# A wait for every sixth gather in a graph network: GpSimd pauses in the kept gathers of the attention layers

## The chip, the core and the metric

The kernel runs on one core of one Trainium2 chip. The metric is the device time of one execution in microseconds. The core has five engines with a queue of instructions each: TensorE (PE), VectorE (DVE), ScalarE (ACT), GpSimd (POOL) and SyncE (SP), which only issues DMAs here. Sixteen DMA engines move the data.

## What is computed

Four graph layers run one after another over 6250 nodes of 128 features and 100000 edges, sorted by destination. Each is followed by a residual sum and a layer norm: an attention network of two layers (L0), a graph convolution (L1), relational attention with eight heads (L2), and a gated unit (L3). The change concerns L0 alone. Cut to what matters:

```python
def _gat_conv(h, src, dst, W, a_src, a_dst, bias):
    g = h @ W
    s = (g * a_src).sum(-1)
    d = (g * a_dst).sum(-1)
    e = jax.nn.leaky_relu(s[src] + d[dst], NEG_SLOPE)
    m = jax.ops.segment_max(e, dst, num_segments=N)
    ...
    ex = jnp.exp(e - m[dst])
    z = jax.ops.segment_sum(ex, dst, num_segments=N)
    alpha = ex / z[dst]
    out = jax.ops.segment_sum(g[src] * alpha[:, None], dst, num_segments=N)
    return out + bias

h = x @ W_node + b_node
for l in range(L):
    h = _gat_conv(h, src_sl, dst_sl, lyr_W[l], att_src[l], att_dst[l], lyr_bias[l])
```

`src_sl` and `dst_sl` are the edges with a loop at every node. Each of the two layers needs the row of the source node of every edge, `g[src]`.

## The kernel before, in words

The edges are cut into 196 groups of 512, four tiles of 128 edges each. The rows of the source nodes come by indirect DMAs that GpSimd issues: one gather brings 128 rows of 128 float32 values (64 KB) into one tile of a group. `gather_group` (line 253) issues the four of a group, each raising the group's landing semaphore by 16.

In the attention layers the gathered rows are kept, that is, written back to a DRAM tensor `edge_v` in the order of the edges, so that they can be loaded in large pieces when they are weighted and summed. `keep_gathers` (line 258) runs on GpSimd: group j goes into slot j mod 7 of the SBUF tile `stash`, and from the eighth group on it waits until the slot's earlier group has been stored. `keep_store` (line 267) runs on SyncE: it waits until the four gathers of a group have landed and issues the store, 256 KB. So up to 28 gathers may be out at once.

A layer needs 196 groups of kept rows, and they are spread over stages, each a block that ends when all engines have ended. The constants `KEPT_FIRST`, `KEPT_PREP` and `KEPT` say which group falls where. Layer 0 gathers from the input `in_x`, layer 1 from the table `gat_tab`.

| stage | kept gathers, layer 0 | kept gathers, layer 1 |
|---|---|---|
| first stage (own code, line 398, not `keep_gathers`) | 48 | none |
| preparation (line 639) | 96 | none |
| logits (`gat_logits`, line 1035) | 316 | 304 |
| softmax (`segment_softmax`, line 1234) | 44 | 40 |
| sums (`gat_sums`, line 1535) | 280 | 440 |

What else a stage does: in the preparation tables are built, and SyncE stores the last of them after its stores of kept rows. In a logits stage VectorE, ScalarE and TensorE make one-hot tiles from `lo_rows`, loaded by ScalarE's queue, and pick the two scores of every edge; they need no gathered row. The softmax stage is a chain of scans on VectorE. In a sums stage SyncE loads the groups of `edge_v` back into `e_values` (`bring`, line 1539), VectorE weights them (lines 1566 to 1568), TensorE sums them. There SyncE's queue is in this order: before the store of the j-th group of the stage it issues loads up to the smaller of 3j+4 and first+j-2, `first` being the number of the stage's first group:

```python
for j in range(live):
    while c < min(3 * j + LOADED, first + j - 2):
        bring(c)
        c += 1
    keep_store(sp, first + j, j // KEEP, j % KEEP, k_land, k_st)
```

`gather_group` is also called by the first stage and by the convolution, the relational attention and the gated unit, which have their own loops and waits.

Of the kernel before, what the change touches and what calls it, by code (L numbers as in the profile page):

```python
# [37 lines left out]
GT = 4  # L38
# [14 lines left out]
KEEP = 7  # L53
WSLOTS = 16
WCOLS = D + 3
EARLY = 5
KEPT_FIRST = 12
KEPT_PREP = 36
KEPT = ((KEPT_PREP, 115, 126), (0, 76, 86))
SLOPE = 0.2  # L60
# [28 lines left out]
def build(nc, A, out):  # L89
    top = ExitStack()  # L90
    with top:
        def sb(stack, name, shape, dt=F32):
            return stack.enter_context(nc.sbuf_tensor(name, shape, dt))
# [6 lines left out]
        def sem(stack, name):  # L100
            s = stack.enter_context(nc.semaphore(name))
            used.append(s)
            return s
# [23 lines left out]
        src_g = sb(top, "src_g", [P, TILES], I32)  # L127
# [112 lines left out]
        before = sb(top, "vt_before", [TP, TC], I32)  # L240
# [9 lines left out]
        def keep_sems(st, name):  # L250
            return ([top.enter_context(nc.semaphore(f"{name}_landed{k}")) for k in range(KEEP)], [sem(st, f"{name}_kept{k}") for k in range(KEEP)])

        def gather_group(pool, rows, tab, edges, s_land):

            for t in range(GT):
                pool.indirect_dma_start(rows[:, t, :], None, tab[:, :], bass.IndirectOffsetOnAxis(ap=edges[:, t:t + 1], axis=0)).then_inc(s_land, 16)  # L256

        def keep_gathers(pool, tab, first, n, s_land, s_st):

            for j in range(n):  # L260
                r, k = j // KEEP, j % KEEP
                if r > 0:
                    pool.wait_ge(s_st[k], r * 16)
                pool.sem_inc(s_turn, 1)
                gather_group(pool, stash[:, k, :, :], tab, src_g[:, (first + j) * GT:(first + j + 1) * GT], s_land[k])

        def keep_store(sp, g, r, k, s_land, s_st):
            sp.wait_ge(s_land[k], r * (16 * GT) + 16 * GT)
# [2 lines left out]
        def keep_rows(sp, first, n, s_land, s_st):  # L271

            for j in range(n):
                keep_store(sp, first + j, j // KEEP, j % KEEP, s_land, s_st)
            for k in range(min(n, KEEP)):
                sp.wait_ge(s_st[k], ((n - 1 - k) // KEEP + 1) * 16)

        gat = ExitStack()
        stash = sb(gat, "stash", [P, KEEP, GT, D])

        with phase() as st:
# [43 lines left out]
            s_tz = sem(st, "p_table_inputs_cleared")  # L325
            early = sb(st, "p_early_edges", [P, KEPT_FIRST, GT], I32)
            k_idx = [sem(st, f"p_early_edges_in{g}") for g in range(KEPT_FIRST)]
            k_land, k_st = keep_sems(st, "p")
            with nc.Block() as block:
                @block.sync  # L330
                def _(sp):

                    def kept(g):
                        keep_store(sp, g, g // KEEP, g % KEEP, k_land, k_st)

                    def edges_of(g):
                        with nc.allow_non_contiguous_dma(reason="edge numbers across partitions"):
                            sp.dma_start(early[:, g, :], A["src"][g * GE:(g + 1) * GE].rearrange("(t p) -> p t", p=P)).then_inc(k_idx[g], 16)
# [17 lines left out]
                    sp.dma_start(grow[:, :, :], edge_rows[:, :].rearrange("(c p) e -> p c e", c=2)).then_inc(s_dl, 16)  # L356
                    for g in range(EARLY, KEPT_FIRST):
                        edges_of(g)
# [3 lines left out]
                    sp.dma_start(lo_rows[:, :].rearrange("(c p) e -> p c e", c=2), lo[:, :, :]).then_inc(s_x, 16)  # L362
                    for g in range(KEEP, KEPT_FIRST):
                        kept(g)
                    for k in range(KEEP):
                        sp.wait_ge(k_st[k], ((KEPT_FIRST - 1 - k) // KEEP + 1) * 16)
                    sp.wait_ge(s_x, 16)
# [18 lines left out]
                @block.gpsimd  # L386
                def _(pool):
                    g = nc.gpsimd
                    g.iota(giota[:, :], pattern=[[HALF_G, 2]], base=0, channel_multiplier=1).then_inc(s_cp, 1)
                    g.iota(viota[:, :], pattern=[[P, VC]], base=0, channel_multiplier=1).then_inc(s_cp, 1)  # L390
                    g.iota(iota_i[:, :], pattern=[[1, P]], base=0, channel_multiplier=0).then_inc(s_cp, 1)
                    g.memset(ident[:, :], 0.0).then_inc(s_cp, 1)
                    pool.wait_ge(s_cp, 4)
                    g.affine_select(out=ident[:, :], in_=ident[:, :], compare_op=ALU.not_equal, fill=1.0,
                                    base=0, pattern=[[-1, P]], channel_multiplier=1).then_inc(s_cp, 1)

                    def gather_early(g):
                        pool.wait_ge(k_idx[g], 16)
                        if g >= KEEP:
                            pool.wait_ge(k_st[g % KEEP], g // KEEP * 16)  # L400
                        pool.sem_inc(s_turn, 1)
                        gather_group(pool, stash[:, g % KEEP, :, :], A["x"], early[:, g, :], k_land[g % KEEP])

                    for g in range(EARLY):
                        gather_early(g)
                    pool.wait_ge(s_gv, 1)
                    for c in range(VC):
                        pool.indirect_dma_start(er[:, c, :, :].rearrange("p a e -> p (a e)"), None, edge_rows[:, :],
                                                bass.IndirectOffsetOnAxis(ap=gvi[:, c:c + 1], axis=0)).then_inc(s_er, 16)
                    for g in range(EARLY, KEPT_FIRST):  # L410
                        gather_early(g)
# [125 lines left out]
        with phase() as st:  # L537
# [68 lines left out]
            with nc.Block() as block:  # L606
                @block.sync
                def _(sp):
# [3 lines left out]
                    def bring_x():  # L612
                        sp.dma_start(x_n[:, 0:(BLOCKS - 1) * D].rearrange("p (b d) -> p b d", d=D),
                                     A["x"][0:(BLOCKS - 1) * P, :].rearrange("(b p) d -> p b d", p=P)).then_inc(s_x, 16)
                        sp.dma_start(x_n[0:N - (BLOCKS - 1) * P, (BLOCKS - 1) * D:BLOCKS * D],
                                     A["x"][(BLOCKS - 1) * P:N, :]).then_inc(s_x, 16)

                    bring_x()
                    keep_rows(sp, KEPT_FIRST, KEPT_PREP - KEPT_FIRST, k_land, k_st)
                    sp.wait_ge(s_bk, 1)  # L620
# [11 lines left out]
                @block.gpsimd  # L632
                def _(pool):
                    g = nc.gpsimd
                    g.iota(tcol_i[:, :], pattern=[[1, TC]], base=0, channel_multiplier=TC).then_inc(s_io, 1)
                    g.iota(viota_i, pattern=[[1, VT]], base=0, channel_multiplier=0).then_inc(s_io, 1)
                    g.iota(vch_i[:, :], pattern=[[VR, RC]], base=0, channel_multiplier=1).then_inc(s_io, 1)
                    g.iota(pid_i[:, :], pattern=[[0, 2]], base=0, channel_multiplier=1).then_inc(s_io, 1)
                    keep_gathers(pool, A["x"], KEPT_FIRST, KEPT_PREP - KEPT_FIRST, k_land, k_st)

# [310 lines left out]
        def gather_rows(pool, rows, tab, s_row, s_used):  # L951

            for g in range(GROUPS):
                k = g % SLOTS
                if g >= SLOTS:
                    n = pool.value_load(done_row[0:1, g - SLOTS:g - SLOTS + 1], min_val=1, max_val=V)
                    pool.wait_ge(s_used, n + RING)
                pool.sem_inc(s_turn, 1)
                gather_group(pool, rows[:, k, :, :], tab, src_g[:, g * GT:(g + 1) * GT], s_row[k])
# [34 lines left out]
        def gat_logits(l):  # L994
# [5 lines left out]
            with phase() as st:  # L1000
# [27 lines left out]
                with nc.Block() as block:  # L1028
                    @block.gpsimd
                    def _(pool):  # L1030
                        nc.gpsimd.iota(pid_i[:, :], pattern=[[0, 1]], base=0, channel_multiplier=1).then_inc(s_pid, 1)
                        pool.wait_ge(s_pid, 1)
                        nc.gpsimd.tensor_copy(pid[:, :], pid_i[:, :]).then_inc(s_pid, 1)
                        pool.wait_ge(s_pid, 2)
                        keep_gathers(pool, gat_src(l), first, last - first, k_land, k_st)
# [128 lines left out]
        def segment_softmax(name, x, heads, last_max=None, aside=None, kept=None):  # L1164
# [12 lines left out]
            with phase() as st:  # L1177
# [31 lines left out]
                with nc.Block() as block:  # L1209
# [19 lines left out]
                    @block.gpsimd  # L1229
                    def _(pool):  # L1230
                        if aside is not None:
                            aside(pool, st)
                        if kept is not None:
                            keep_gathers(pool, kept[0], kept[1], kept[2] - kept[1], k_land, k_st)
# [1561 lines left out]
```

## Time and profile before

| | |
|---|---|
| three runs, us | 6002.7, 6010.06, 6011.24 |
| median, us | 6010.06 |
| the profiled execution's own time, us | 6007.97 |
| its span in the profile, us | 6006.2 |
| busy share of the span: PE, DVE, ACT, POOL | 59%, 60%, 26%, 69% |

The span runs from the first instruction of the profiled execution to its last; its own time has 1.8 us around that. Busy shares are averages over stages with different limits. The two attention layers take the first 2.2 ms or so. A gather shows twice in a trace: as an instruction of GpSimd (DMA_INDIRECT, the time in which GpSimd writes it out), and by its landing, told from the start of that instruction to the update of the semaphore.

### The profile page before, as it was taken

The numbers are of one execution on the slowest core, as the hardware profiler recorded it, in microseconds if no ns is written. First come the engines' busy times: TensorE is split into PE (matmuls) and PEld (weight loads), VectorE is DVE, ScalarE is ACT, GpSimd is POOL, SyncE is SP. The second block draws the span as 40 slices with busy tenths as digits, with TensorE's granted clock in tenths as the row PEclk, the third lists the DMA queues.
The fourth block names the chain that finished last, engine by engine and source line by source line (L and its number), as shares of the span: only waits on it lengthen the run. The fifth ranks groups of instructions, "written<-read, shape, count | busy, mean of one in ns | idle before, by whom it ended". The sixth has DMA issues, their size and how long they took to land. (4 is left out here: it accounts for less than half of the span.)

```text
span 6006.2 us, 104124 instructions
## 1 busy us (share of the span) xinstructions
PE 3537.5 (59%) x29332; PEld 2948.6 (49%) x29332; DVE 3584.3 (60%) x10985; ACT 1537.3 (26%) x3920; POOL 4169.1 (69%) x4416
## 2 busy tenths in 40 slices
PE   4666255566364443444554799999975863333446
PEld 2555255455353333334454577777754752333434
DVE  4499477699573234444454688888878952222335
ACT  0377001377100011000000455555540140000004
POOL 6677777377777746777776577777776447777772
PEclk8655599655596556666666899999987986666668
DMA  5588477488585544566672466666654722222211
GB/s 163 158 242 243 144 247 239 131 241 243 160 248 174 154 121 130 166 177 179 188 200 61 135 207 206 207 207 206 207 148 118 205 82 53 53 53 53 53 53 36
DMA packets 564729, 944.25 MB, mean 157 GB/s; under 512 B 122022, under 2 KB 226111, under 8 KB 563599
## 3 DMA queue, kind: packets, MB, share of 16 engines
q1 hardware_dynamic: 263779, 403.40, 20.8%
q0 software_dynamic: 140576, 316.92, 20.8%
q10 hardware_dynamic: 159840, 217.27, 11.9%
q8 instruction: 279, 4.57, 0.3%
q14 instruction: 255, 2.09, 0.1%
HBM read 703.64 MB, written 235.53 MB: 156 GB/s over the span
## 5 line engine op out<-in xcount | busy, mean ns | idle before, releaser
L256 POOL DMA_INDIRECT s_rows<-rel_tab,src_v x832 | 809.8, 973 | 272.2 <-issue 244.7
L256 POOL DMA_INDIRECT stash<-gat_tab,src_g x784 | 778.5, 993 | 251.6 <-issue 238.0
L256 POOL DMA_INDIRECT gcn_rows<-gcn_tab,src_g x784 | 749.9, 957 | 249.1 <-issue 233.5
L256 POOL DMA_INDIRECT ggn_rows<-ggn_tab,src_g x784 | 744.9, 950 | 247.9 <-issue 241.2
L256 POOL DMA_INDIRECT stash<-in_x,src_g x736 | 735.9, 1000 | 236.7 <-issue 223.2
L1597 PE MATMUL e_psb<-tmp,e_oh 128*128 x3328 | 540.6, 323 | 536.2 <-DVE e_oh L1568 450.6
L1597 PEld LDWEIGHTS e_psb<-tmp,e_oh 128*128 128x128 f32 x3328 | 484.9, 227 | 592.2 <-issue 592.1
L2117 PE MATMUL gcn_pso<-gcn_rows,gcn_oh 128*128 x1952 | 412.9, 382 | 530.7 <-SPq L965 516.6
L1944 PE MATMUL ggn_pso<-ggn_rows,ggn_oh 128*128 x1952 | 377.0, 374 | 587.2 <-SPq L965 575.6
L1160 PE MATMUL g_psc<-g_parts,g_oh 128*128 128x52 bf16 x9408 | 474.3, 221 | 319.1 <-DVE g_oh L1079 272.1
L1944 PEld LDWEIGHTS ggn_pso<-ggn_rows,ggn_oh 128*128 128x128 f32 x1952 | 354.8, 278 | 610.0 <-issue 607.1
L2117 PEld LDWEIGHTS gcn_pso<-gcn_rows,gcn_oh 128*128 128x128 f32 x1952 | 362.4, 279 | 546.9 <-issue 545.6
L1160 PEld LDWEIGHTS g_psc<-g_parts,g_oh 128*128 128x128 bf16 x9408 | 425.3, 120 | 368.6 <-DVE g_oh L1079 320.4
L1869 DVE TENSOR_TENSOR acc<-acc,ggn_pso 128x128 f32 x244 | 70.0, 287 | 714.2 <-PE ggn_pso L1944 711.6
L2057 DVE TENSOR_TENSOR acc<-acc,gcn_pso 128x128 f32 x244 | 69.2, 284 | 549.9 <-PE gcn_pso L2117 548.4
L1566 DVE COPY tmp<-gx 128x12 f32<-128x12 f32 x392 | 84.9, 217 | 445.9 <-DMA e_values<-edge_v 366.7
L1052 ACT ACTIVATE acc<-g_lo_rows,g_neg_pid 128x512 f32<-128x512 bf16 x392 | 283.0, 722 | 209.3 <-DVE g_oh L1079 196.1
L1568 DVE TENSOR_TENSOR e_oh<-iota,drel_v 128x512 f32<-128x512 f32 x416 | 284.1, 684 | 17.6 <-PE e_psb L1597 17.6
L2592 ACT ACTIVATE s_hm<-s_psr,tm_v 128x128 f32<-128x128 f32 x832 | 237.8, 369 | 172.6 <-PE s_psr L2527 172.6
L2049 DVE TENSOR_SCALAR gcn_oh<-iota,dst_tab,w_tab 128x128 f32<-128x128 f32 x976 | 276.6, 363 | 0.0
L1610 ACT ACTIVATE acc<-e_psb 128x128 f32<-128x128 f32 x98 | 27.2, 278 | 948.6 <-PE e_psb L1597 948.6
L1567 DVE TENSOR_TENSOR tmp<-e_values,gx 128x512 f32<-128x512 f32 x392 | 268.8, 686 | 0.0
(503 smaller groups left out, 8131.3 us busy)
## 6 DMA issues: line engine op xcount, KB each, us to landing
edge_v<-stash SPq DMA_DIRECT2D x392, 256.0 KB, 2.3
g_lo_rows<-lo_rows ACTq DMA_DIRECT2D x392, 256.0 KB
e_values<-edge_v SPq DMA_DIRECT2D x392, 256.0 KB
oh_dram<-tmp ACTq DMA_DIRECT2D x208, 256.0 KB, 5.3
s_oh<-oh_dram SPq DMA_DIRECT2D x208, 256.0 KB
edge_v<-acc SPq DMA_DIRECT2D x208, 256.0 KB
r_values<-edge_v SPq DMA_DIRECT2D x208, 256.0 KB, 3.0
tmp<-drel_rows ACTq DMA_DIRECT2D x208, 128.0 KB
```

Source lines behind the costliest of these rows:

```text
L256: pool.indirect_dma_start(rows[:, t, :], None, tab[:, :], bass.IndirectOffsetOnAxis(ap=edges[:, t:t + 1], axis=0)).then_inc(s_land, 16)
L1052: nc.scalar.activation(sq[:, k % 2, :], trow[:, k, GE:2 * GE], ACT.Square, bias=neg_pid[:, :]).then_inc(s_sq, 1)
L1160: m = nc.tensor.matmul(ps_c[k % 2][:, a * GT + t, 0:NBP], oh[:, k, a * GE + t * P:a * GE + (t + 1) * P], part[:, a, n, :], start=(n == 0), ...
L1566: v.tensor_copy(wv4[:, k, :, D:WCOLS], w.rearrange("p h t -> p t h"))
L1567: v.tensor_tensor(wv4[:, k, :, 0:D], vr[:, k % LOADED, :, :], w[:, 0, :].unsqueeze(2).to_broadcast([P, GT, D]), ALU.mult)
L1568: v.tensor_tensor(oh[:, k % RING, :, :], iota[:, :].unsqueeze(1).to_broadcast([P, GT, P]), drel_v[:, bass.ds(n * GT, GT)].unsqueeze(2).to_ ...
L1597: nc.tensor.matmul(ps_b[:, bass.ds(bank, 1), 0:WCOLS].rearrange("p o d -> p (o d)"), oh[:, k, t, :], wv[:, bass.ds(slot, 1), :].rearrange( ...
L1869: v_.tensor_tensor(ab, ab, ps_o[k % 2][:, 0:D], ALU.add).then_inc(s_acc, 1)
L1944: m = nc.tensor.matmul(ps_o[k % 2][:, 0:D], oh[:, k % 2, t, :], rows[:, bass.ds(slots[k], 1), t, :].rearrange("p o d -> p (o d)"), start=( ...
L2049: i = v.tensor_scalar(oh[:, k % 2, t, :], iota[:, :], dst_tab[:, col_], w_tab[:, col_], ALU.is_equal, ALU.mult)
L2117: m = mm(ps_o[k % 2][:, 0:D], oh[:, k % 2, t, :], rows[:, bass.ds(slots[k], 1), t, :].rearrange("p o d -> p (o d)"), start=(t == 0), stop= ...
L2592: m = f(hm[:, h, t, :], ps_r[h][:, t, D:2 * D], ACT.Copy, scale=tm_v[:, bass.ds(n * GT + t, 1)])
```

## The change

`gather_group` takes a function that it calls ahead of each of the four gathers. `keep_gathers` gives it `pause`, which counts the gathers of this call (i is the number of the one issued last) and after every sixth waits on GpSimd until that one has landed. The value is that of gather i on the semaphore of its slot: 64 for every earlier group in the slot, and 16 for each gather of its own group up to it. As a group has four gathers, the wait falls ahead of a group or in its middle. Other callers of `gather_group` give no function and are as before.

```diff
+RUN = 6
...
-        def gather_group(pool, rows, tab, edges, s_land):
+        def gather_group(pool, rows, tab, edges, s_land, before=None):
 
             for t in range(GT):
+                if before is not None:
+                    before(t)
                 pool.indirect_dma_start(rows[:, t, :], None, tab[:, :], bass.IndirectOffsetOnAxis(ap=edges[:, t:t + 1], axis=0)).then_inc(s_land, 16)
...
                 if r > 0:
                     pool.wait_ge(s_st[k], r * 16)
+                def pause(t):
+                    i = j * GT + t - 1
+                    if i > 0 and (i + 1) % RUN == 0:
+                        pool.wait_ge(s_land[i // GT % KEEP], (i // GT // KEEP) * (16 * GT) + (i % GT + 1) * 16)
+
                 pool.sem_inc(s_turn, 1)
-                gather_group(pool, stash[:, k, :, :], tab, src_g[:, (first + j) * GT:(first + j + 1) * GT], s_land[k])
+                gather_group(pool, stash[:, k, :, :], tab, src_g[:, (first + j) * GT:(first + j + 1) * GT], s_land[k], pause)
```

GpSimd's instructions at the start of the preparation stage before: `w_kept0` is the semaphore of the stores from slot 0, "x28" stands for 28 gathers in a row.

```order
L638 IOTA vt_pid_i 128x2
L256 DMA stash<-in_x,src_g 128x128 x28
L256 DMA stash<-in_x,src_g 128x128 [waits w_kept0]
L256 DMA stash<-in_x,src_g 128x128 x3
L256 DMA stash<-in_x,src_g 128x128 [waits w_kept1]
```

The same place after the change; `w_landed1` is the semaphore of the gathers into slot 1.

```order
L646 IOTA vt_pid_i 128x2
L259 DMA stash<-in_x,src_g 128x128 x6
L259 DMA stash<-in_x,src_g 128x128 [waits w_landed1]
L259 DMA stash<-in_x,src_g 128x128 x5
L259 DMA stash<-in_x,src_g 128x128 [waits w_landed2]
L259 DMA stash<-in_x,src_g 128x128 x5
L259 DMA stash<-in_x,src_g 128x128 [waits w_landed4]
L259 DMA stash<-in_x,src_g 128x128 x5
L259 DMA stash<-in_x,src_g 128x128 [waits w_landed5]
L259 DMA stash<-in_x,src_g 128x128 x3
L259 DMA stash<-in_x,src_g 128x128 [waits w_kept0]
```

No gather has moved; four waits for a landing stand among the first 28 gathers, where there was none.

At the start of the first sums stage GpSimd's instructions after the change are these, some rows into it (`e0_` are this stage's semaphores):

```order
L259 DMA stash<-in_x,src_g 128x128 [waits e0_landed5]
L259 DMA stash<-in_x,src_g 128x128 x3
L259 DMA stash<-in_x,src_g 128x128 [waits e0_kept0]
L259 DMA stash<-in_x,src_g 128x128
L259 DMA stash<-in_x,src_g 128x128 [waits e0_landed0]
L259 DMA stash<-in_x,src_g 128x128
L259 DMA stash<-in_x,src_g 128x128 [waits e0_kept1]
L259 DMA stash<-in_x,src_g 128x128 x3
L259 DMA stash<-in_x,src_g 128x128 [waits e0_kept2,e0_landed1]
```

The waits for a slot's store are where they were; the waits for a landing stand between them, in the middle of a group (`e0_landed0`) or ahead of one, together with the other (`e0_kept2,e0_landed1`).

## Rows read from the trace of the kernel before

**Rows 1.** The page: busy us of each engine, share of the span, instructions.
```profile
PE 3537.5 (59%) x29332; PEld 2948.6 (49%) x29332; DVE 3584.3 (60%) x10985; ACT 1537.3 (26%) x3920; POOL 4169.1 (69%) x4416
```

**Rows 2.** The page's groups, kept gathers: busy, mean ns | idle before, its causes.
```profile
L256 POOL DMA_INDIRECT stash<-gat_tab,src_g x784 | 778.5, 993 | 251.6 <-issue 238.0
...
L256 POOL DMA_INDIRECT stash<-in_x,src_g x736 | 735.9, 1000 | 236.7 <-issue 223.2
```

**Rows 3.** Windows: length; busy PE, PEld, DVE, ACT, POOL (x instructions); PEclk, DMA share, GB/s.
```profile
234.80:616.00 381.20, 237.01 (x4704) 212.60 (x4704) 378.14 (x988) 264.53 (x392) 290.23 (x299) 0.50 0.81 239
616.00:637.10 21.10, 0.00 (x0) 0.00 (x0) 0.00 (x0) 0.00 (x0) 16.06 (x17) 0.50 0.33 103
709.00:1081.50 372.50, 216.17 (x1536) 195.91 (x1536) 254.70 (x578) 27.72 (x134) 287.25 (x280) 0.92 0.76 234
...
1613.00:1830.00 217.00, 133.85 (x932) 122.63 (x933) 157.49 (x359) 10.62 (x52) 167.64 (x163) 0.91 0.79 243
1830.00:2187.10 357.10, 149.41 (x607) 128.64 (x605) 100.08 (x221) 16.87 (x81) 272.71 (x278) 0.53 0.51 156
```

**Rows 4.** Timeline of POOL, first logits' end: start, duration, what [idle before <-releaser].
```profile
636.12 0.94 POOL L256 DMA_INDIRECT stash<-in_x,src_g  x1 [0.30 <-issue]
643.44 0.94 POOL L256 DMA_INDIRECT stash<-in_x,src_g  x1 [6.37 <-POOLq L111]
```

**Rows 5.** Timeline of DVE: its first instruction behind each stage's end.
```profile
233.79 0.22 DVE L1121 CAST g_parts<-dcol 128x52 bf16<-128x52 f32 x1 [51.27 <-PEq L111]
...
642.81 0.24 DVE L1281 MEMSET g_sm_first<- 1x224 f32 x1 [26.92 <-PEq L111]
...
708.58 0.17 DVE L1571 MEMSET e_zero<- 128x131 f32 x1 [32.63 <-PEq L111]
...
1551.86 0.24 DVE L1281 MEMSET g_sm_first<- 1x224 f32 x1 [12.89 <-PEq L111]
...
1612.35 0.17 DVE L1571 MEMSET e_zero<- 128x131 f32 x1 [27.69 <-PEq L111]
```

**Rows 6.** Waits of the whole span: us in total, times, longest.
```profile
DVE tmp L1566 <- DMA e_values<-edge_v: 366.7, 129, 6.0
```

**Rows 7.** DMA issues at 93:219, 643.4:703, 709:1081.5, 1613:1830, 1830:2187.1: median us to landing.
```profile
stash<-in_x,src_g POOLq DMA_INDIRECT x96, 2.6
...
stash<-in_x,src_g POOLq DMA_INDIRECT x44, 2.5
...
stash<-in_x,src_g POOLq DMA_INDIRECT x280, 3.9
...
stash<-gat_tab,src_g POOLq DMA_INDIRECT x163, 3.8
...
stash<-gat_tab,src_g POOLq DMA_INDIRECT x278, 2.7
```

**Rows 8.** The tile `stash`, POOL alone, 709:1085.
```profile
DMA to landing us min/median/max: 2.4/3.9/5.5
```

**Rows 9.** Timelines of POOL and SP: a group's fourth gather and its store, twice.
```profile
289.65 0.94 POOL L256 DMA_INDIRECT stash<-in_x,src_g  x1 [0.31 <-issue]
294.29 0.32 SPq L269 DMA_DIRECT2D edge_v<-stash  x1
...
1335.59 0.94 POOL L256 DMA_INDIRECT stash<-gat_tab,src_g  x1 [0.30 <-issue]
1340.02 0.32 SPq L269 DMA_DIRECT2D edge_v<-stash  x1
```

**Rows 10.** Timelines of DVE and POOL: indirect DMAs that wait for an engine.
```profile
44.99 0.17 DVE L444 CAST gvi<-gv 128x2 int32<-128x2 f32 x1
45.43 0.94 POOL L408 DMA_INDIRECT tmp<-edge_rows,gvi  x1 [16.44 <-DVE gvi L444]
...
234.78 0.97 POOL L256 DMA_INDIRECT stash<-in_x,src_g  x1 [0.82 <-ACT g_neg_pid L1041]
```

**Rows 11.** DMA queue of ScalarE, 234.8:616: packets, MB, share of 16 engines.
```profile
q10 hardware_dynamic: 28224, 51.39, 42.3%
```

## The prediction

> **What bounds the kernel now.** I began with the page's busy times: GpSimd (POOL) is the busiest engine, 4169.1 us or 69% of the span [rows 1]. The groups of GpSimd's instructions come next: the kept gathers, the only ones that the change touches, are 736 from `in_x` and 784 from `gat_tab`, of 1000 and 993 ns each, and the idle time before them is almost all "issue", the 0.30 us between one gather and the next [rows 2]. So GpSimd hardly ever waits for data there: it sends a gather every (735.9 + 236.7)/736 = 1.3 us.
>
> Whether that matters is read by stage. In the first logits stage VectorE works 378 of 381 us and then stops, while GpSimd sends 17 more gathers in 21 us in which no other engine does anything [rows 3]. Its last gather takes 0.94 us with 0.30 us of issue ahead, and the next waits only for the block's own end, 6.37 us [rows 4]. So 1.25 us is the step in quiet. VectorE's idle time shows the same at every stage's end: 51.27, 26.92, 32.63, 12.89 and 27.69 us behind the block end, in the order preparation, first logits, first softmax, second logits, second softmax [rows 5]. Other work runs inside those gaps too (SyncE's last tables after the preparation), but it all comes after GpSimd's last gather. In the two sums stages the gathers run to the end (280 in 372.5 us, then 163 and 278 [rows 3]), and VectorE's waits for `e_values`, 366.7 us over both [rows 6], hang on them by the code: SyncE loads three groups per group that landed and stands in line behind each landing. So from the preparation to the end of the second sums stage GpSimd's stream of gathers sets the time; in the closest case, the second logits stage, VectorE is ready some 6 us before (12.89 less a block end of 6.4).
>
> **The change part by part.** Nothing is removed or moved; a wait is added ahead of the 7th, 13th, ... gather of each call of `keep_gathers`. With n gathers that is the whole part of (n-1)/6: 15 of 96 in the preparation, 52 of 316 and 50 of 304 in the logits stages, 7 of 44 and 6 of 40 in the softmax stages, 46 of 280 and 73 of 440 in the sums stages, 249 in all. The last gathers of a stage have none behind them. The arithmetic on the semaphore adds no instruction of its own; the wait rides on the gather.
>
> *Price of one wait.* Without it the next gather starts one step after the sixth: 1.25 us in quiet, 381.2/299 = 1.27 in the logits stages, 372.5/280 = 1.33 in the first sums stage, 217.0/163 = 1.33 and 357.1/278 = 1.28 in the second [rows 3]. With it, it starts when the sixth has landed and GpSimd has woken. Queued behind it are only later gathers; who waits for those is SyncE's store of each group, then SyncE's loads, then VectorE.
>
> *Landing.* Counted from the start of the gather, the medians are 2.6 us in the preparation, 2.5 in the softmax stages, 3.9 in the first sums stage, and in the second 3.8 while the DMA engines move 243 GB/s and 2.7 after that at 156 [rows 3, 7]; the least of the 280 in the first sums stage is 2.4 [rows 8]. The logits stages have no landing rows. There I take SyncE's store, which starts when the fourth gather of a group has landed: 289.65 to 294.29 and 1335.59 to 1340.02, so 4.64 and 4.43 us [rows 9]; I use 4.5 as it stands now.
>
> *Waking.* No gather here waits for a gather. The nearest row is the indirect DMA that waits for VectorE's `gvi`: that ends at 45.16, the DMA starts at 45.43, so 0.27 us [rows 10]. The far end is 0.82 us, a first gather behind GpSimd's own cast at the start of a block [rows 10]. I take 0.27, as it is the same kind of instruction waiting for another engine in mid-block.
>
> *Less crowding.* The pauses thin the traffic, so landings get shorter. From the second sums stage, 1.1 us for 87 GB/s is 0.0126 us per GB/s. In the logits stages the broadcast loads on their own queue take 42.3% of the DMA engines' time [rows 11], of 81% in all [rows 3]; gathers and stores, the other half, fall to about 0.72 of their rate, so 239 GB/s fall to some 210 and the landing to 4.1 us; in the sums stages, where loads are tied to gathers, some 190 GB/s and 3.1 us. These are estimates from the rows.
>
> *The sum.*
> - Preparation: 15 x (2.6 + 0.27 - 1.25) = 24 us.
> - First logits: 4.1 + 0.27 - 1.27 = 3.1 per wait. Six gathers then take 7.65 + 3.1 = 10.75 us, so 35 waits fall in VectorE's 381 us and 17 after it, in quiet, at 2.5 + 0.27 - 1.25 = 1.52: 108 + 26 = 134 us.
> - Second logits, taken alike: 35 x 3.1 + 15 x 1.52 = 131 us.
> - Softmax: 13 x 1.52 = 20 us. VectorE's part ends well before, so all of it counts.
> - First sums: 46 x (3.1 + 0.27 - 1.33) = 94 us.
> - Second sums: 27 x 2.04 while crowded, 46 x (2.65 + 0.27 - 1.28) after: 55 + 75 = 130 us.
>
> Together 533 us. The profiled execution took 6007.97 us, for a span of 6006.2 and 1.8 us around it; that is 2.1 us under the median of the three runs (6010.06). 6008 + 533 = **6541 us**, about 9% slower. Nothing behind the second sums stage is touched, so its 3.8 ms are costed at nothing; no cover is needed as no instruction there changes.
>
> *Bounds.* Below: every landing 2.4 us, 249 x 1.42 = 354 us; and if the pauses also gave back all that these gathers take above 0.94 us, (1000 - 940) x 736 + (993 - 940) x 784 ns = 86 us [rows 2], 268 us are left: 6276. Above: no landing gets shorter, 146 + 143 in the logits stages (34 waits each at 3.5 us, the rest at 1.52), 131 and 152 in the sums, 24 and 20: 616 us, 6624. A wake-up of 0.82 us adds 249 x 0.55 = 137 us to either.
>
> The Trainium skill ("DMA: Bandwidth & Descriptors", Anatomy of one DMA — SWDGE (gpsimd) path) fits a GpSimd DMA as about 2.0 us fixed plus bytes/436e3. For these 64 KB that is 2.15 us; put in the place of all landings it would give 249 x (2.15 + 0.27 - 1.25) = 291 us, or 6299. The least landing of the first sums stage, 2.4 us, and the medians from 2.5 up speak against it here, and the rows decide.
>
> **The rivals.**
> - *Full relief.* Once GpSimd pauses, every landing is as short as in the softmax stages: 249 x 1.52 = 378 us, 6386. For it: landings follow the traffic (3.8 against 2.7 us). Against it: half of the traffic in the logits stages is the broadcast loads of `lo_rows` [rows 11], which VectorE and ScalarE keep asking for, pauses or not. The Trainium skill (same page, Latency and other measured facts) says that a lighter HBM load makes the fixed cost smaller, because the receipt of the write dominates it; 3.8 against 2.7 us agrees in direction. Chance 0.20.
> - *No relief, or slow waking.* A burst of six after a pause meets the same crowd, or GpSimd wakes late: 6624, to 6678 with the forecast's landings and a wake-up of 0.82. Chance 0.22.
> - *The other side: gathers that get cheaper.* If the lengthened gathers come from too many in flight, the pauses would give back up to 86 us, 5922. It decides from the point where a wait costs under 86/249 = 0.35 us, that is, where the sixth has landed 1.33 us after its start. For it speaks that the mean gather takes 60 and 53 ns more than one in quiet. Against it: the least landing is 2.4 us, and the last gather of the first logits stage takes 0.94 us at the end of 316 sent without a pause [rows 4]. Chance 0.02.
> - *The change does not act.* If the count waited for were already there, nothing would change: 6008. The count is that of the sixth gather on its own semaphore, sixteen per gather, and none is behind it in flight. Chance 0.02.
>
> **How the numbers follow.** The forecast has 0.54, full relief 0.20, no relief 0.22, the two others 0.02 each. What tells from no change is 0.2%, 12 us. All cases but the last two lie hundreds of us above that: faster 0.02, same 0.02, slower 0.96. The range goes down to full relief and up past no relief: 6380 to 6680 us. It leaves out the far ends that need two extremes at once.
>
> **What would show it.** Right: 249 kept gathers whose idle time is ended by a landing instead of "issue", 1.5 to 2 us each in softmax and preparation, around 3 in the logits stages; stage ends later by 24, 134, 20 for both softmax stages, 94, 131 and 130 us; VectorE idle at the logits' ends for some 160 and 145 us instead of 27 and 13; nothing new after the second sums stage. Wrong: landings of the sixth under 2 us, a stage that ends as before, or a step between unpaused gathers that falls below 1.25 us.

## The result and the profile after

The change makes the kernel slower by a tenth: 6629.34 us (median of 8 runs, 6619.14 to 6636.93) against 6010.5 us, ratio 1.1032 with a 95% interval of 1.102 to 1.1045. That is 618.8 us more; forecast were 533, and 6541 us in a range of 6380 to 6680. The profiled execution has a span of 6632.7 us.

The page's groups of the kept gathers, after (to be read beside [rows 2]):

```profile
L259 POOL DMA_INDIRECT stash<-gat_tab,src_g x784 | 787.7, 1005 | 562.1 <-DMA stash<-gat_tab,src_g 349.4
...
L259 POOL DMA_INDIRECT stash<-in_x,src_g x736 | 738.3, 1003 | 543.9 <-DMA stash<-in_x,src_g 343.6
```

The gathers themselves take 9.2 and 2.4 us more. What grew is the idle time before them, and its cause is new: a landing of a gather. GpSimd's waits over the whole span (us in total, times, longest) count them:

```profile
POOL stash L259 <- issue: 399.7, 1311, 0.4
POOL stash L259 <- DMA stash<-gat_tab,src_g: 349.4, 129, 4.7
POOL stash L259 <- DMA stash<-in_x,src_g: 343.6, 120, 5.9
```

129 + 120 = 249 waits, 693.0 us. Issue before a gather fell from 475.5 us in the kernel before to 399.7, as the waits took its place 249 times, so 617 us are left, nearly all of the 626.5 us by which the two spans differ.

The windows by stage after, columns as in [rows 3]; the first two make up the first logits stage, then the first sums stage, the second logits stage in two, the second sums stage in two, and all that follows:

```profile
262.40:636.80 374.40, 236.27 (x4704) 212.83 (x4704) 371.71 (x988) 264.39 (x392) 205.65 (x205) 0.50 0.71 210
636.80:805.80 169.00, 0.00 (x0) 0.00 (x0) 0.03 (x1) 0.00 (x0) 105.60 (x112) 0.50 0.28 86
889.50:1389.70 500.20, 294.24 (x1538) 266.52 (x1539) 255.36 (x579) 27.53 (x133) 285.40 (x280) 0.71 0.56 175
1464.40:1838.60 374.20, 236.06 (x4704) 212.73 (x4704) 371.21 (x988) 264.56 (x392) 206.95 (x205) 0.50 0.72 210
1838.60:1989.00 150.40, 0.00 (x0) 0.00 (x0) 0.04 (x1) 0.00 (x0) 94.26 (x100) 0.50 0.28 87
2066.10:2338.00 271.90, 172.63 (x896) 156.68 (x896) 148.00 (x337) 10.05 (x49) 153.56 (x150) 0.72 0.59 182
2338.00:2813.50 475.50, 163.79 (x650) 141.66 (x648) 110.53 (x243) 17.49 (x84) 289.98 (x290) 0.52 0.40 124
2813.50:6632.70 3819.20, 2384.85 (x16024) 1940.57 (x16022) 2157.07 (x7505) 899.75 (x2706) 2600.52 (x2829) 0.79 0.47 134
```

In each logits stage GpSimd now sends 112 and 100 gathers after everything else has ended, where it sent 17 in the first before. What follows the second sums stage takes 3819.2 us; in the kernel before, whose span is 6006.2 and whose window of it begins at 2187.1 [rows 3], 3819.1. So the loss lies in the attention layers alone, in these parts (length of GpSimd's stream of gathers in each stage, first start to last end, before and after):

| stage | before, us | after, us | more | forecast |
|---|---|---|---|---|
| preparation | 124.9 | 154.0 | 29 | 24 |
| first logits | 402.3 | 543.4 | 141 | 134 |
| both softmax | 113.5 | 134.9 | 21 | 20 |
| first sums | 372.3 | 500.2 | 128 | 94 |
| second logits | 388.2 | 524.6 | 136 | 131 |
| second sums | 574.2 | 747.3 | 173 | 130 |
| sum | | | 629 | 533 |

The first gather of the preparation came 1.7 us earlier, so the stages' 629 us agree with the spans. VectorE's idle time at the stages' ends, after (its answers to [rows 5], the last columns in brackets), shows who was waited for:

```profile
261.38 0.22 DVE L1129 CAST g_parts<-dcol 128x52 bf16<-128x52 f32 x1 [80.55 <-PEq L112]
...
811.46 0.24 DVE L1289 MEMSET g_sm_first<- 1x224 f32 x1 [174.63 <-PEq L112]
...
888.89 0.17 DVE L1579 MEMSET e_zero<- 128x131 f32 x1 [44.54 <-PEq L112]
...
1995.05 0.24 DVE L1289 MEMSET g_sm_first<- 1x224 f32 x1 [156.41 <-PEq L112]
...
2065.51 0.17 DVE L1579 MEMSET e_zero<- 128x131 f32 x1 [37.67 <-PEq L112]
```

It grew by 29, 148, 12, 144 and 10 us. The logits' two grew by 7 and 7 us more than GpSimd's streams, because VectorE's own part got shorter there, 374.4 and 374.2 us against 381.2 for the first [rows 3], with nothing won by it. In the sums stages VectorE's waits for `e_values` went from 366.7 us [rows 6] to 704.7.

Where a pause is long or short is seen in the late part of the second sums stage, on the timelines of GpSimd and SyncE (start, duration, what, idle before and its releaser):

```profile
2600.20 0.94 POOL L259 DMA_INDIRECT stash<-gat_tab,src_g  x1 [0.30 <-issue]
2601.44 0.94 POOL L259 DMA_INDIRECT stash<-gat_tab,src_g  x1 [0.30 <-issue]
2604.24 0.94 POOL L259 DMA_INDIRECT stash<-gat_tab,src_g  x1 [1.86 <-DMA stash<-gat_tab,src_g]
...
2607.99 1.41 POOL L259 DMA_INDIRECT stash<-gat_tab,src_g  x1 [0.30 <-issue]
2609.70 0.94 POOL L259 DMA_INDIRECT stash<-gat_tab,src_g  x1 [0.30 <-issue]
2610.95 0.94 POOL L259 DMA_INDIRECT stash<-gat_tab,src_g  x1 [0.30 <-issue]
2614.63 1.22 POOL L259 DMA_INDIRECT stash<-gat_tab,src_g  x1 [2.74 <-DMA stash<-gat_tab,src_g]
```

```profile
2604.00 0.32 SPq L277 DMA_DIRECT2D edge_v<-stash  x1
2604.41 0.38 SPq L1552 DMA_DIRECT2D e_values<-edge_v  x1
2611.01 0.32 SPq L277 DMA_DIRECT2D edge_v<-stash  x1
2611.42 0.38 SPq L1552 DMA_DIRECT2D e_values<-edge_v  x1
```

The gather of 2601.44 is the fourth of its group: SyncE sees it landed and stores at 2604.00, 2.56 us after its start, and GpSimd goes on at 2604.24. The gather of 2607.99 is the fourth of the next group; it has landed by 2611.01, and SyncE sends 256 KB out and 256 KB in. The next pause is behind the gather of 2610.95, the second of the group after, which is under way just then, and GpSimd goes on only at 2614.63, 3.68 us after its start. So a sixth gather that ends a group costs 1.55 us over a step of 1.25, one in the middle of a group 2.43.

### The profile page after: what moved, and what is told of

Read it like the earlier page. It is cut to its first block and busy times, and to the rows that moved or that the text cites. A ratio compares the mean times of both kernels' runs of the same rounds, so it can differ in the third digit from the quotient of the medians.

```text
span 6632.7 us, 104124 instructions
## 1 busy us (share of the span) xinstructions
PE 3661.4 (55%) x29332; PEld 3061.9 (46%) x29332; DVE 3569.4 (54%) x10985; ACT 1537.4 (23%) x3920; POOL 4179.4 (63%) x4416
## 5 line engine op out<-in xcount | busy, mean ns | idle before, releaser
L259 POOL DMA_INDIRECT stash<-gat_tab,src_g x784 | 787.7, 1005 | 562.1 <-DMA stash<-gat_tab,src_g 349.4
L259 POOL DMA_INDIRECT stash<-in_x,src_g x736 | 738.3, 1003 | 543.9 <-DMA stash<-in_x,src_g 343.6
L1605 PE MATMUL e_psb<-tmp,e_oh 128*128 x3328 | 670.7, 374 | 727.3 <-DVE e_oh L1576 668.1
L1605 PEld LDWEIGHTS e_psb<-tmp,e_oh 128*128 128x128 f32 x3328 | 601.5, 273 | 796.8 <-issue 795.9
L1574 DVE COPY tmp<-gx 128x12 f32<-128x12 f32 x392 | 78.1, 199 | 745.8 <-DMA e_values<-edge_v 704.7
```

The lines of the kernel that those rows point to most:

```text
L1574: v.tensor_copy(wv4[:, k, :, D:WCOLS], w.rearrange("p h t -> p t h"))
L1605: nc.tensor.matmul(ps_b[:, bass.ds(bank, 1), 0:WCOLS].rearrange("p o d -> p (o d)"), oh[:, k, t, :], wv[:, bass.ds(slot, 1), :].rearrange( ...
```

## The experiments

The theory to be tested: a wait costs GpSimd the time from the start of the gather it asks for to its landing, plus the wake-up, less the step it replaces; this adds up over waits and stages, since GpSimd's stream sets the end of each; and in the sums stages the landing hangs on where in a group the wait falls, because SyncE's store and loads follow the landing of a group's fourth gather. All kernels are the changed one with the edit shown, and each does the whole computation. "Start to start" below is the time from the start of the gather that is waited for to the start of the next one.

**Waits for gathers that have long landed.**

```diff
-                    i = j * GT + t - 1
-                    if i > 0 and (i + 1) % RUN == 0:
-                        pool.wait_ge(s_land[i // GT % KEEP], ...)
+                    i, old = j * GT + t - 1, (j * GT + t - 1) // GT - 2
+                    if old >= 0 and (i + 1) % RUN == 0:
+                        pool.wait_ge(s_land[old % KEEP], (old // KEEP + 1) * (16 * GT))
```

> The waits stay where they are (242 of the 249: the first of each stage falls away), but each asks for a group that was sent six to eight gathers earlier. Theory: a wait costs the time from the start of the gather it asks for to its landing, plus the wake-up, less the steps that GpSimd would have taken anyway. A gather sent six steps (7.5 us) ago has landed in all but a few cases, so this should run like the kernel before: 6010 us, at most 20 more. Rival: the wait itself, a second condition on the gather, costs GpSimd something each time. At the wake-up of 0.27 us taken from the trace that would be 65 us, 6075; were it the whole price of the change, 6610.

Measured: 6011.4 us against 6010.4, ratio 1.0 (0.999 to 1.0009). GpSimd's waits in its profile have no line for a landing, and one for issue as before (475.5 us in 1561 times there):

```profile
POOL stash L259 <- issue: 475.8, 1561, 0.3
```

So 242 added waits cost nothing that can be measured. The rival falls: it is not the wait, it is what it waits for.

**Half as many waits, and twice as many.** `RUN = 12` and `RUN = 3` in place of 6.

> A wait after every twelfth gather, 123 in place of 249. Theory: the price is paid per wait and does not depend on how many there are, so about half of the change's 619 us: 6300 to 6330. Rival: the pauses thin the traffic, and fewer pauses leave it denser, so each is dearer: by the landings of the kernel before (4.5 us in the logits stages, 3.9 in the sums) some 0.4 us more in each of the 90 crowded ones, 6350 or more.

Measured: 6338.78 us, ratio 1.0551 (1.0533 to 1.0569).

> A wait after every third gather, 503 in place of 249. Theory of a fixed price: 2.02 times 619 us, so 7260. Rival, relief by thinner traffic: GpSimd's rate falls further, landings come down towards the 2.5 us of the quiet stages and the price from 2.5 towards 1.55 us per wait: 6790 if wholly, around 7050 if half.

Measured: 7040.61 us, ratio 1.171 (1.1691 to 1.173). With 123, 249 and 503 waits the kernel loses 328, 619 and 1030 us, that is 2.67, 2.49 and 2.05 us per wait. A fixed price gives 7260 for the last, 220 too much, so it falls as a description: on average a wait is cheaper the more there are. The first number, 6339, lies between the two expectations and would not have told them apart alone. GpSimd's waits in the first logits stage, twelve and three gathers apart, show the price on average:

```profile
POOL stash L259 <- DMA stash<-in_x,src_g: 85.1, 26, 5.0
```

```profile
POOL stash L259 <- DMA stash<-in_x,src_g: 265.8, 104, 4.5
```

and in the changed kernel:

```profile
POOL stash L259 <- DMA stash<-in_x,src_g: 152.0, 52, 4.9
```

85.1/26 = 3.27 us idle per wait, 265.8/104 = 2.56, and 152.0/52 = 2.92 between them.

Two things are mixed in this fall. The more waits there are, the more of them come after VectorE's part of the stage has ended, where it is quiet: 6 of 26, 18 of 52 and 51 of 105 with a wait after every twelfth, sixth and third gather. And within VectorE's part alone the time start to start falls too, from 4.70 to 4.39 and 4.23 us (20, 34 and 54 waits); after its end it is 2.71, 2.89 and 2.81 us, without a trend. So there is relief, but it makes up less than half of the fall, however the two are split, and whether thinner traffic or fewer gathers in flight gives it was not separated. In the sums stages the three kernels cannot be compared in this way, because their waits stand at other places in a group: all of those after every twelfth gather behind a group's fourth, but only half of those after every sixth.

**The logits stages alone, and the sums stages alone.** `keep_gathers` gets a switch, on in one call only:

```diff
-        def keep_gathers(pool, tab, first, n, s_land, s_st):
+        def keep_gathers(pool, tab, first, n, s_land, s_st, pauses=False):
-                    if i > 0 and (i + 1) % RUN == 0:
+                    if pauses and i > 0 and (i + 1) % RUN == 0:
-                        keep_gathers(pool, gat_src(l), first, last - first, k_land, k_st)
+                        keep_gathers(pool, gat_src(l), first, last - first, k_land, k_st, True)
```

This is the call of the logits stages; for the sums stages the `True` goes into their call instead.

> The change's waits in the two logits stages alone, 102 of 249. Theory: each stage ends with GpSimd's last gather, so stages add up; these two were longer by 141 and 136 us in the changed kernel's trace: 6010 + 277 = 6287. Rival: part of a stage's loss is made up or passed on at the next stage's start (stores late, other semaphores), and the parts do not add: off by more than 15 us from that.

Measured: 6288.39 us, ratio 1.0459 (1.0441 to 1.0476), 278 us more where 277 were expected.

> The change's waits in the two sums stages alone, 119 of 249. Theory: they add 128 and 173 us, as in the changed kernel's trace: 6010 + 301 = 6311. By the prediction's terms, with a sixth gather that lands like an average one in thinner traffic, 94 + 130 = 224: 6234. This is also what the next two are compared with.

Measured: 6298.66 us against 6006.38, ratio 1.0489 (1.047 to 1.0508): 292 us. Together 570, and with the 50 us that the preparation and the softmax stages grew in the changed kernel 620, against 619 measured for the whole. The stages add up, and the 224 us of the prediction's terms for the sums stages do not hold.

**The place of the wait in the group**, in the sums stages alone (on top of the switch), behind the fourth gather of each group or behind the second:

```diff
-                    if pauses and i > 0 and (i + 1) % RUN == 0:
+                    if pauses and i > 0 and i % GT == 3:
...
+                    if pauses and i > 0 and i % GT == 1:
```

> Waits in the sums stages alone, each behind the fourth gather of a group (178). Theory of the burst: the landing of a group's fourth gather sets off SyncE's store and up to three loads, and gathers that are in flight during those land late; the one waited for here is started 3.75 us after the burst began and lands near its end, some 3.0 us in the crowded part, 2.6 later. 110 waits at 2.0 and 68 at 1.55 us: 325 us, 6335. Rival: the place in the group is of no matter, each wait costs what the 119 cost, 2.5 us: 178 x 2.5 = 445, 6455.

Measured: 6310.75 us, ratio 1.0502 (1.0483 to 1.0522). That is 304 us, where the theory's sum was 325: the difference that it made between the crowded and the late part is not seen, since start to start is 3.18 us over the first 160 gathers of the second sums stage and 3.15 over the rest, and the steps without a wait were about 0.04 us shorter in both stages than in the kernel before.

> The same with each wait behind the second gather of a group (180). Theory of the burst: the group's fourth gather lands 3.9 us after GpSimd resumes, and the gather that is waited for next, started at 3.75 us, meets the store and the loads set off then: 110 waits at 3.0 and 70 at 2.3 us, 490 us, 6500, so over 120 us slower than with the waits behind the fourth. Rival: the same 6455 as there, within 20 us.

Measured: 6514.66 us, ratio 1.0847 (1.0826 to 1.0867). The same chip, almost the same number of waits, the same transfers: 304 us against 508. GpSimd's waits of the whole span, which are those of the second sums stage (`gat_tab`) and the first (`in_x`), behind the fourth gather:

```profile
POOL stash L259 <- DMA stash<-gat_tab,src_g: 206.2, 109, 3.5
POOL stash L259 <- DMA stash<-in_x,src_g: 132.1, 69, 3.2
```

and behind the second:

```profile
POOL stash L259 <- DMA stash<-gat_tab,src_g: 324.5, 110, 5.1
POOL stash L259 <- DMA stash<-in_x,src_g: 228.0, 70, 4.3
```

1.89 and 1.91 us idle per wait, against 2.95 and 3.26. The rival, by which the place is of no matter, asked for some 6455 in both and falls from both sides. Another rival, the mean traffic, falls as well: in the first sums stage the kernel with the longer pauses moves less (columns as in [rows 3]; behind the fourth, then behind the second):

```profile
707.80:1197.80 490.00, 299.04 (x1539) 266.90 (x1540) 257.05 (x579) 27.52 (x133) 293.82 (x280) 0.72 0.55 178
707.40:1290.00 582.60, 331.66 (x1544) 295.17 (x1544) 256.66 (x579) 27.53 (x133) 290.80 (x280) 0.64 0.48 150
```

There the median landing of all 280 gathers is 3.2 us with the waits behind the fourth and 2.7 behind the second, but the gathers that are waited for land after 2.87 and 3.95 us in the mean. Note that 178 waits behind a group's end cost hardly more than the 119 of `RUN = 6` (304 us, 292).

The trace of `RUN = 3` has all four places within one stage. Over the first 160 gathers of its first sums stage, start to start is 4.30 us behind a group's second gather, where SyncE's store and loads start from about 0.1 us before to 1.5 us after the start of the gather that is waited for. It is 3.34 us behind the third, 3.04 behind the fourth, and 2.80 behind the first, where the store starts only 1.2 us after that gather's start and the loads after it (13 or 14 waits each). So what counts is less the place than what SyncE starts as that gather sets out. And the store alone does little of it: in the quiet end of the changed kernel's two logits stages, where SyncE stores but does not load `e_values`, start to start is 3.01 us in mid-group and 2.75 at a group's end (17 waits each).

**One load per landing.**

```diff
-                            while c < min(3 * j + LOADED, first + j - 2):
+                            while c < min(j + LOADED, first + j - 2):
```

> The changed kernel with SyncE loading one group in place of three per group that landed in the sums stages (the rest is loaded after the last gather, so the stages end later; the computation is whole). Only the steps of GpSimd are of interest. Theory of the burst: with one load per landing the pauses behind a sixth gather in mid-group come down from 4.15 and 4.5 us to 3.6, those behind one that ends a group from 4.1 and 3.9 to 2.8 to 3.0, as both already are in the late part of the second sums stage. Rival: the length of a pause in the first sums stage does not hang on the loads: 4.0 us as before. Time: the loads that are put off cost VectorE some 185 us at the end of the first sums stage and 120 in the second, 90 us come back: about 6840.

Measured in a single run: 6888.47 us, 48 more than expected, which was not followed up. GpSimd's waits in the two sums stages:

```profile
POOL stash L259 <- DMA stash<-in_x,src_g: 101.7, 46, 3.0
...
POOL stash L259 <- DMA stash<-gat_tab,src_g: 161.0, 73, 3.1
```

In the first sums stage 46 waits take 101.7 us where they took 143.7 in the changed kernel, 2.21 against 3.12 each. Over the first 160 gathers of the stage the time start to start is 3.58 us in the middle of a group and 2.72 at its end (13 of each), against 4.15 and 4.10 in the changed kernel; of the second sums stage, 3.53 and 2.72 against 4.50 and 3.89. That is what was expected. With three loads per landing the pauses are long at both places. A sixth gather that ends a group starts 1.0 us after the last of three loads, which lands 3.4 us after that start; the single load starts 2.1 us ahead of it and has landed 0.8 us after its start (means of the first 160 gathers of the first sums stage, the landings as far as they are on record). The mean traffic of that stage fell too, to 123 GB/s from 175, so this run alone could not tell the loads from the traffic; the two kernels before it do.

## Why the prediction was right, and where it was short

*What bounds the kernel* was right: every stage with kept gathers ended later by what GpSimd lost in it, `logits_only` and `sums_run6` add up, and nothing behind 2813.5 us moved.

*The count and the price of a wait* were right in kind: 249 waits, each from the start of the sixth to its landing plus a short wake-up. From the landing to the next gather's start it was 0.26 us in each of the 103 waits of the changed kernel whose landing is on record, so the 0.27 us hold, and the far end of 0.82 does not.

*Less crowding* was right for the logits stages. Forecast were 210 GB/s, a landing of 4.1 us, so 4.37 us from the sixth to the next gather, and 35 such waits in VectorE's part. Measured were 210 GB/s, 4.39 and 4.36 us, and 34 in each. These stages have no landing on record before or after, and the 4.5 us at the start of that estimate came from two stores, so the nearness to a few hundredths is in part luck. The 7 and 5 us by which the two stages were sized too small are made up by quiet waits of 2.89 us where 2.77 were taken and by 0.02 to 0.03 us more, on average, in each of the 263 and 253 steps without a wait.

**The step that failed is the size of the landing in the sums stages**: "some 190 GB/s and 3.1 us". The traffic did thin, to 175 and 182 GB/s, and the median gather did land sooner, 3.3 us where 3.9 were. (These medians are of the gathers whose landing is on record, 200 of the 280 in the first sums stage after and only 40 before, so the "least of the 280" was the least of 40; the 40 alone went from 3.9 to 3.4.) But the gather waited for is not the median one. It takes 4.09 us start to start in the first sums stage and 4.19 in the crowded part of the second, where 3.37 were taken, and 3.24 in the late part for 2.92. 46 x 0.72 + 26 x 0.82 + 47 x 0.32 = 69 us, most of the 77 by which these two stages were sized too small and of the 96 of the whole sum; most of the rest is the second stage's steps without a wait, 0.02 us longer each. `sums_end4`, `sums_mid4`, `run3` and `one_load` show why: a pause starts the stream anew, and so fixes where the sixth gather stands to the store and the loads that SyncE sends at the landing of each group. The rows of before could not show this, as they are medians over all gathers; what they did show, that SyncE sends three loads per group that landed, was in the text and was not used for the price.

*Preparation and softmax* came out at 29 and 21 us for 24 and 20. In the preparation the first pause alone was 5.9 us idle, some 4 us more than the price that was taken.

*Rivals.* Full relief (6386) fell: the logits stages kept 210 GB/s and 4.4 us steps. "No relief" gave 6624, 5 us from the measurement, by the sum of two errors: its logits terms were too high (146 and 143, measured 141 and 136), its second sums term too low (152 for 173). Its first sums term was near (131, measured 128): there the gather waited for did land as late as the median one before, 4.09 us start to start where no relief gives 3.9 + 0.27 = 4.17. For the logits stages `run12` and `run3` show relief, 4.70 against 4.23 us start to start in VectorE's part of the first. Gathers did not get cheaper (1003 and 1005 ns for 1000 and 993), and the change did act; `old_landed` adds that waits which ask for an old landing do neither good nor harm. The 291 us that followed from the fit in the Trainium skill ("DMA: Bandwidth & Descriptors", Anatomy of one DMA — SWDGE (gpsimd) path) are less than half of what was lost. That fit has no term for what other queues send. The median landing was 2.6 us even in the first softmax stage after the change, where the fit gives 2.15.

No version here beats the kernel before. Every kernel whose waits wait for something is slower, and the one whose waits are free equals it.

## What to carry to other kernels

A wait for a DMA on the engine that issues a stream of them cost here the whole flight of that DMA plus 0.26 us, less one step. Where that engine set the end of its stage, all of it showed. If a wait is needed, let it ask for a transfer that is several steps old (six to eight here), which cost nothing. Price such a wait by the transfer it asks for, not by the median of its kind: look at what other queues send at the moment at which that one is under way. And before taking the price times the count, ask whether the wait itself sets off or shifts those other transfers.

## What was not expected of the hardware

With the same transfers per group and a mean of 124 GB/s, in the late part of the second sums stage, the time start to start was 3.64 us in mid-group and 2.83 at a group's end (24 and 23 pauses). In the timeline above that difference goes with 512 KB that SyncE sends 0.06 and 0.47 us after the start of the gather that is waited for. And VectorE's part of the logits stages got 7 us shorter when GpSimd paused; which of its 988 instructions gained was not tried.
